# Low parts of five weight pieces of a feed-forward on GpSimd in place of VectorE

## The chip, the cores and the metric

The kernel runs on all 8 cores of one Trainium2 chip. Each core works on half of one of four sequences with a margin, and no core talks to another. The metric is the device time of the slowest core in microseconds.

## The reference, cut to what matters

The computation is a block of three parts: half a feed-forward part, an attention, and half the same feed-forward part again. The feed-forward part is itself a stack of two layers, each with a local attention (windows of 128 tokens, 8 heads of 64) and a gated projection:

```python
for l in range(DEPTH):                       # DEPTH = 2, inside _L0_ffn_ref
    x = _layer(x, wqkv[l], q_scale[l], k_scale[l], wo[l], ln_g[l], ln_b[l], w1[l], b1[l], w2[l], b2[l])
...
    x = x + o @ wo
    h = shift_token(x)
    h = (h - mu) / jnp.sqrt(var + 1e-05) * lg + lb
    h = h @ w1 + b1                          # 256 -> 2 x 682
    a, g = jnp.split(h, 2, axis=-1)
    x = x + (a * gelu(g)) @ w2 + b2          # 682 -> 256
...
x = x + 0.5 * _L0_ffn_ref(_layernorm(x), ...)
x = x + _L0_attn_ref(_layernorm(x), ...)
x = x + 0.5 * _L0_ffn_ref(_layernorm(x), ...)
```

## The kernel before, in words

**High and low parts.** Every product is made of numbers split in two: a high part, rounded by a copy to the matmul's type, and a low part, the number less its high part. A product is then three matmuls: high by high, low by high and high by low (lines 745 to 747). The weights are split on the chip as well.

**Weights.** A feed-forward block (`local_block`, run twice as "ffn1" and "ffn2") has two layers. The weights of a layer come in 13 pieces (`PIECES`, line 287): four for the attention's projection (128x768), two for its output (128x512), four for the first projection of the feed-forward (kind "1", 128x682: two halves of the columns by two of the rows) and three for the second (kind "2", 128x768, 128x512 and 128x256). A piece passes through three steps. SyncE loads it into one of three rooms (stage WD, line 705; one piece has a room of its own), as soon as the piece that was there before is split: it waits on `piece_split` (line 708). ScalarE copies it to its high part (stage WS, line 960, the copy is line 971). VectorE subtracts (line 1114) and counts up `piece_split`. TensorE waits on that count ahead of the first use of each kind, in every feed-forward stage (FA, FB, F2; lines 921 and 924) and at a layer's start (lines 874 and 911).

**Order of the work.** A planner's table by hand (`SCHEDULES`, lines 1381 and 1424 for the weights) gives each stage of each tile of 128 tokens a due time. `whole_plan` (line 364) sorts all stages by it, and every engine runs its share of the one sorted list, in that order. An engine's queue is in order: an instruction that waits holds all behind it.

The stages that matter here, for tile n: A1 (projection to queries, keys, values; VectorE reduces squares and turns them by the rope), AN (GpSimd: inverse norms, sum and scaling of keys, then of queries, lines 1294 to 1306), A2 (TensorE transposes these, ScalarE copies high parts, VectorE subtracts low parts, GpSimd copies keys, line 1316), S (scores in four blocks; VectorE reads a block's maximum at line 1170 and so frees the one bank for the next block), C and PV (attention), D1 and D2 (output projection), E1 (layer norm statistics: VectorE lines 1192 to 1195, GpSimd's small step in 1319 and 1321), EN and E2 (normalise, transpose), FA, FB, F2 (the feed-forward, by groups of up to two tiles; GpSimd makes the low parts of its activations at line 1328). X and XN are the layer norm ahead of the first block (GpSimd lines 1251 and 1253), RS scales rope tables (lines 1271 and 1276).

**The edge.** One tile is where a core's half begins. For it GpSimd multiplies by a mask: the kept half tile ahead of H (line 1288, needed by TensorE's transposes) and the shifted half of x ahead of E1 (line 1284). VectorE's E1 of that tile waits for the latter:

```python
wait_shifted(eng, n)
if edge_done.has((stage, n)):
    eng.wait_ge(edge_done.semaphore, edge_done.value((stage, n)))
eng.wait_ge(work.freed(("y", n)), work.turn(("y", n)))
eng.bn_stats(bn[:, 0, :], x_tok[:, t, 0:P])
```

The due times of the pieces in a block's first layer are:

```python
"weights": [("qkv", 0.215, 0.435), ("o", 0.684, 4.223), ("1", 1.781, 6.009), ("2", 3.056, 7.829)],    # ffn1
"weights": [("qkv", -0.053, 0.000), ("o", 4.586, 3.488), ("1", 5.557, 3.772), ("2", 7.997, 6.753)],   # ffn2
```

The first number of each is the first layer's, added to the first tile's turn (-0.044 and 1.934). So in ffn1 the pieces of kind "1" stand at 1.74, between AN of tile 0 and X of tile 3, and those of kind "2" at 3.02, behind A2 of tile 1 (2.91) and ahead of H of the edge tile (3.57) and AN of tile 2 (3.69). In ffn2 they stand at 7.50, between AN and A2 of one tile, and at 9.94, behind A2 of the last tile and ahead of E1 of the edge tile (9.95). These four places are called A, B (first block), C and D (second block) below.

## Time and profile before

| | |
|---|---|
| Time, median of 3 runs | 1077.91 us (1075.1 to 1078.69) |
| The profiled execution | 1079.74 us, span 1077.9 us on its slowest core |
| Spans of the cores | 1065.4 to 1077.9 us |
| TensorE busy | 81% of the span |
| VectorE, ScalarE, GpSimd busy | 61%, 51%, 40% |
| TensorE's mean granted clock | 0.877 of full speed |

Times in the profile are microseconds from the start of the span on the slowest core, unless marked ns. PE is TensorE's matmuls, PEld its weight loads, DVE is VectorE, ACT ScalarE, POOL GpSimd; L1114 is line 1114 of the kernel. In a timeline, a bracket holds the idle time ahead of an instruction and what released it. Consecutive like instructions stand in one row with their count.

### The profile page before, as it was taken

To read this page: it belongs to the slowest core of one execution; us is meant where nothing else is said; L and a number is where in the kernel's file an instruction comes from. 1 tells how busy PE (TensorE), PEld (TensorE's weight loads), DVE (VectorE), ACT (ScalarE), POOL (GpSimd) and SP (SyncE) were. 2 spreads that over 40 slices of the span, in tenths; PEclk is the share of its full clock that TensorE was granted. 3 is DMA by queue.
4 is the path that set the end of the run, shared out by engine and by line. 5 is a ranking of instruction groups with operands and counts; after the bars stand their busy time and mean duration, and the time that the engine had idled before them with its cause. 6 is when DMAs were issued, how large, how long until landed. Compare 5 with 4: busy or idle time off the path is not lost. (4 is left out here: it accounts for less than half of the span.)

```text
span 1077.9 us, 16837 instructions; the slowest of 8 cores (1065.4 to 1077.9 us)
## 1 busy us (share of the span) xinstructions
PE 869.9 (81%) x5841; PEld 734.6 (68%) x5841; DVE 654.1 (61%) x1847; ACT 544.5 (51%) x986; POOL 427.9 (40%) x620
## 2 busy tenths in 40 slices
PE   2668987988888988865777898996678888798996
PEld 2547876878777888765555555555567877678995
DVE  5777846665767553576877777006767446666242
ACT  3436555645655655333344666672546544465342
POOL 7575735445546422653211100007654134653121
PEclk9789988999999999977688999998789988777687
DMA  7110001000110003001000012100111110200000
GB/s 181 50 54 9 8 8 55 9 9 9 34 47 9 3 24 79 5 2 49 1 1 1 1 57 50 16 2 1 31 40 47 32 34 13 70 2 5 4 11 21
DMA packets 46980, 29.18 MB, mean 27 GB/s; under 512 B 29854, under 2 KB 42288, under 8 KB 46896
## 3 DMA queue, kind: packets, MB, share of 16 engines
q1 hardware_dynamic: 46896, 28.10, 9.8%
q8 instruction: 48, 0.79, 0.3%
q14 instruction: 36, 0.29, 0.1%
HBM read 25.73 MB, written 0.66 MB: 24 GB/s over the span
## 5 line engine op out<-in xcount | busy, mean ns | idle before, releaser
L1328 POOL TENSOR_TENSOR ffn_actT_lo<-ffn_act,ffn_actT_hi 128x256 fp32r<-128x256 f32 (+1 forms) x84 | 57.4, 692 | 145.5 <-ACT ffn_actT_hi L1060 145.2
L745 PE MATMUL ffn_work_ps<-ffn_hnT_hi,ffn_w_hi 128*128 128x256 f32 (+1 forms) x336 | 102.9, 306 | 14.1 <-DVE ffn_kA L1074 4.7
L1011 ACT ACTIVATE ffn_probs<-ffn_st_ps 128x512 f32<-128x512 f32 (+1 forms) x108 | 59.6, 558 | 85.5 <-PE ffn_st_ps L799 83.7
L747 PE MATMUL ffn_work_ps<-ffn_hnT_hi,ffn_w_lo 128*128 128x256 f32 (+1 forms) x336 | 100.9, 300 | 0.0
L2098 DVE CUSTOM_DVE_ANT_0 attn_s_ps<-attn_s_ps,attn_rough_mask 128x512 f32<-128x512 f32 (+3 forms) x160 | 91.4, 627 | 15.5 <-PE attn_s_ps L1751 15.3
L746 PE MATMUL ffn_work_ps<-ffn_hnT_lo,ffn_w_hi 128*128 128x256 f32 (+1 forms) x336 | 100.4, 299 | 0.0
L1296 POOL TENSOR_TENSOR ffn_inv<-ffn_inv,minus_half 128x8 f32<-128x8 f32 x53 | 88.9, 1678 | 4.4
L745 PE MATMUL ffn_work_ps<-ffn_wqkv_hi,ffn_hT_hi 128*128 128x512 f32 x160 | 77.3, 483 | 13.2 <-DVE ffn_kA L1074 7.1
L1734 PE MATMUL attn_st_ps<-attn_qT,attn_kT 128*128 128x256 f32 x288 | 78.3, 355 | 9.7 <-ACT attn_qT L1976 4.9
L774 PE MATMUL ffn_s_ps<-ffn_kA,ffn_qA 128*128 128x256 f32 (+1 forms) x208 | 50.3, 326 | 44.0 <-DVE ffn_top L1170 38.9
L1219 DVE SCALAR_TENSOR_TENSOR ffn_act<-ffn_work_ps,ffn_b,ffn_act 128x256 f32<-128x256 f32 (+1 forms) x84 | 38.6, 463 | 76.4 <-PE ffn_work_ps L747 46.6
L798 PE MATMUL ffn_st_ps<-ffn_qA,ffn_kA 128*128 128x256 f32 (+1 forms) x216 | 80.7, 375 | 0.0
L813 PE MATMUL ffn_o_ps<-ffn_v,ffn_probs 128*128 128x65 f32 x416 | 80.2, 283 | 0.0
L745 PEld LDWEIGHTS ffn_work_ps<-ffn_hnT_hi,ffn_w_hi 128*128 128x128 f32 x336 | 66.0, 196 | 17.9 <-issue 5.7
L1734 PEld LDWEIGHTS attn_st_ps<-attn_qT,attn_kT 128*128 128x128 f32 x288 | 53.9, 207 | 34.0 <-ACT attn_probs L1931 17.0
L1170 DVE CUSTOM_DVE_ANT_0 ffn_s_ps<-ffn_s_ps,band 128x256 f32<-128x256 f32 (+1 forms) x176 | 68.9, 432 | 12.0 <-PE ffn_s_ps L774 12.0
L1931 ACT ACTIVATE attn_probs<-attn_st_ps 128x512 f32<-128x512 f32 x96 | 55.2, 596 | 37.3 <-PE attn_st_ps L1743 24.6
L1751 PE MATMUL attn_s_ps<-attn_kT,attn_qT 128*128 128x512 f32 (+3 forms) x160 | 64.0, 454 | 12.4 <-DVE attn_top_of_block L2098 8.3
L811 PE MATMUL ffn_o_ps<-ffn_v,ffn_probs 128*128 128x65 f32 x368 | 72.3, 280 | 0.0
L746 PE MATMUL ffn_work_ps<-ffn_wqkv_lo,ffn_hT_hi 128*128 128x512 f32 x160 | 70.9, 443 | 0.0
L774 PEld LDWEIGHTS ffn_s_ps<-ffn_kA,ffn_qA 128*128 128x128 f32 x208 | 35.5, 211 | 51.7 <-issue 41.8
L1051 ACT ACTIVATE ffn_act<-ffn_work_ps,ffn_b 128x256 f32<-128x256 f32 (+1 forms) x84 | 38.1, 458 | 63.1 <-PE ffn_work_ps L747 41.1
(213 smaller groups left out, 2714.2 us busy)
## 6 DMA issues: line engine op xcount, KB each, us to landing
ffn_staged<-in_L_ffn_w SPq DMA_DIRECT2D x16, 341.0 KB, 3.4
ffn_staged<-in_L_ffn_wqkv SPq DMA_DIRECT2D x14, 384.0 KB, 4.8
ffn_rot<-in_rope_local SPq DMA_DIRECT2D x27, 128.0 KB, 3.6
ffn_staged<-in_L_ffn_wo SPq DMA_DIRECT2D x8, 256.0 KB, 3.8
ffn_x_shift<-x_tile SPq DMA_DIRECT2D x26, 63.5 KB
ffn_staged<-in_L_ffn_w SPq DMA_DIRECT2D x4, 384.0 KB, 4.7
x_tile<-in_L_attn_x SPq DMA_DIRECT2D x8, 128.0 KB, 7.1
ffn_staged<-in_L_ffn_w SPq DMA_DIRECT2D x4, 256.0 KB, 3.5
```

The costliest lines, as they stand in the source:

```text
L745: eng.matmul(out, ahi, bhi, start=(k == 0), stop=False)
L746: eng.matmul(out, ahi, blo, start=False, stop=False)
L747: last = eng.matmul(out, alo, bhi, start=False, stop=(k == len(parts) - 1))
L774: last = eng.matmul(out, qA[:, h, i % RQ, :], keys, start=True, stop=True)
L798: eng.matmul(out3, kA[:, h, a, :], queries(qA, h), start=False, stop=False)
L811: eng.matmul(out[:, m, :], probs[:, (j - 1) % 2, h, P:2 * P], v1[:, of_v(j - 1), h, :], start=True, stop=False)
L813: last = eng.matmul(out[:, m, :], probs[:, j % 2, h, 0:P], v1[:, of_v(j), h, :], start=starts(j), stop=True)
L1170: last = eng.tensor_tensor_reduce(rough, rough, band[:, keys], 1.0, MASKED, ALU.add, ALU.max, top[:, n % 2, h:h + 1])
L1296: chain.step(eng.tensor_tensor(inv[:, n % 2, mine], inv[:, n % 2, mine], c["minus_half"][:, mine], ALU.pow))
L1734: last = eng.matmul(bank[:, m * PT:(m + 1) * PT], kT[:, h // 2, j * P:(j + 1) * P], qT[:, h // 2, h % 2, n % 2, :], start=True, stop=not m ...
L1751: eng.matmul(bank[:, 0:tiles * P], qT[:, h // 2, h % 2, n % 2, t * P:(t + 1) * P], kT[:, h // 2, b * SW * P:(b * SW + tiles) * P], start=T ...
L2098: last = eng.tensor_tensor_reduce(keys, keys, mask, 1.0, MASKED, ALU.add, ALU.max, to)
```

## The change

In the first layer of each block, the low parts of five pieces are made by GpSimd in place of VectorE: the two pieces of the second half of the columns of the first projection, and all three of the second projection. They keep their places in the plan. GpSimd counts them on a semaphore of its own, and those who wait for pieces wait for both counts where any of GpSimd's are among them.

```diff
--- before.py
+++ after.py
@@ -292,6 +292,11 @@
     def pieces_until(layer, kind):
 
         return max(n for n, piece in enumerate(pieces) if piece[0:2] == (layer, kind)) + 1
+
+    def of_gpsimd(n):
+
+        layer, kind, i, _ = pieces[n]
+        return layer == 0 and (kind == "2" or (kind == "1" and i == 1))
 
 
 
@@ -496,7 +501,7 @@
             return counts.get(semaphore.num, 0)
 
         piece_in = [sem(f"piece_in{n}") for n in range(SLOTS + 1)]
-        piece_hi, piece_split = sem("piece_hi"), sem("piece_split")
+        piece_hi, piece_split, piece_split_2 = sem("piece_hi"), sem("piece_split"), sem("piece_split_2")
         scales_in, tables_in, rot_done_sem = sem("scales_in"), sem("tables_in"), sem("rot_done")
         rot_in = [sem(f"rot_in{t}") for t in range(FIRST, NT)]
         set_once = sem("set_once")
@@ -626,7 +631,14 @@
             edge_done = events(edge_sem, [item[:2] for item in plan if item[0] in ("H", "E1") and is_edge(item[1])])
 
             act_hi, act_lo = events(act_hi_sem, act_chunks), events(act_lo_sem, act_chunks)
-            splits, once = base(piece_split), base(set_once)
+            splits, splits_2, once = base(piece_split), base(piece_split_2), base(set_once)
+
+            def wait_split(engine, end):
+
+                theirs = sum(of_gpsimd(n) for n in range(end))
+                engine.wait_ge(piece_split, splits + end - theirs)
+                if theirs:
+                    engine.wait_ge(piece_split_2, splits_2 + theirs)
 
             def wait_for_room(engine):
 
@@ -705,7 +717,7 @@
                     if stage == "WD":
                         held = piece_before(n)
                         if held is not None:
-                            sp.wait_ge(piece_split, splits + held + 1)
+                            wait_split(sp, held + 1)
                         load_piece(n)
                     if stage == "RT":
 
@@ -871,7 +883,7 @@
                     if stage == "A1":
                         if starts(n):
 
-                            eng.wait_ge(piece_split, splits + pieces_until(layer_of(n), "qkv"))
+                            wait_split(eng, pieces_until(layer_of(n), "qkv"))
                         qkv(n)
                     if stage == "A2":
                         if n == 0:
@@ -908,7 +920,7 @@
                     if stage == "D2":
                         if starts(n) or not full(n - 1):
 
-                            eng.wait_ge(piece_split, splits + pieces_until(layer_of(n), "o"))
+                            wait_split(eng, pieces_until(layer_of(n), "o"))
 
                         eng.wait_ge(work.freed(("D1", n)), work.turn(("D1", n)))
                         product(work.fill(eng, ("y", n))[:, 0:D], [(oT_hi[:, k, :], oT_lo[:, k, :], wo_hi[:, k, :],
@@ -918,10 +930,10 @@
                         eng.wait_ge(hn_done.semaphore, hn_done.value(n))
                         transposes((stage, n), [hn[:, k * P:(k + 1) * P] for k in range(KD)])
                     if stage in ("FA", "FB"):
-                        eng.wait_ge(piece_split, splits + pieces_until(layer_of(groups[n][0]), "1"))
+                        wait_split(eng, pieces_until(layer_of(groups[n][0]), "1"))
                         feed_forward_in(n, CHUNKS[stage])
                     if stage == "F2":
-                        eng.wait_ge(piece_split, splits + pieces_until(layer_of(groups[n][0]), "2"))
+                        wait_split(eng, pieces_until(layer_of(groups[n][0]), "2"))
                         feed_forward_out(n)
                     yield
 
@@ -1108,7 +1120,7 @@
                         eng.scalar_tensor_tensor(out=x_tok[:, slot(n), :], in0=x_tok[:, slot(n), :], scalar=x_mv[:, 0:1],
                                                  in1=x_rstd[:, 0:1].to_broadcast([P, D]), op0=ALU.subtract,
                                                  op1=ALU.mult).then_inc(x_norm_sem, 1)
-                    if stage == "WS":
+                    if stage == "WS" and not of_gpsimd(n):
                         source, hi, lo = weights_in(n)
                         eng.wait_ge(piece_hi, base(piece_hi) + n + 1)
                         eng.tensor_tensor(lo, source, hi.bitcast(F32), ALU.subtract).then_inc(piece_split, 1)
@@ -1263,6 +1275,10 @@
                             last = eng.tensor_copy(kB[:, h, :, :].rearrange("p r k -> p (r k)"),
                                                    c["ident"][:, HD + h:HD + h + 1].to_broadcast([P, RQ * P]))
                         last.then_inc(set_once, 1)
+                    if stage == "WS" and of_gpsimd(n):
+                        source, hi, lo = weights_in(n)
+                        eng.wait_ge(piece_hi, base(piece_hi) + n + 1)
+                        eng.tensor_tensor(lo, source, hi.bitcast(F32), ALU.subtract).then_inc(piece_split_2, 1)
                     if stage == "RS":
 
                         layer, t = layer_of(n), slot(n)
@@ -1342,7 +1358,8 @@
             for n in range(SLOTS + 1):
                 signals.leave(piece_in[n], piece_count(max(m for m in range(len(pieces)) if of_slot(m) == n)))
             signals.leave(piece_hi, base(piece_hi) + len(pieces))
-            signals.leave(piece_split, splits + len(pieces))
+            signals.leave(piece_split, splits + sum(not of_gpsimd(n) for n in range(len(pieces))))
+            signals.leave(piece_split_2, splits_2 + sum(of_gpsimd(n) for n in range(len(pieces))))
             signals.leave(scales_in, base(scales_in) + 32)
             signals.leave(tables_in, base(tables_in) + 16 * TABLES)
             signals.leave(set_once, once + 3)
@@ -1358,7 +1375,7 @@
             part.banks_left = {"work": [work.last(n) for n in range(4)], "s": [sc.last(0)],
                                "st": [st.last(n) for n in range(2)], "o": [ov.last(0)]}
             part.qk_read = (work_ready, work.fills(("qk", end, 1)))
-            part.weights_split = (piece_split, splits + len(pieces))
+            part.weights_split = (piece_split, splits + sum(not of_gpsimd(n) for n in range(len(pieces))))
             part.attention_read = (work_ready, work.fills(("y", end)))
             part.ended = (work_ready, work.fills(("z", len(groups) - 1, len(groups[-1]) - 1)))
             part.x_written = {tile_of(n): (work.freed(("z", *place[n])), work.turn(("z", *place[n])))
```

## Rows read from the trace of the kernel before

**Rows 1.** The page, busy time, share of the span and instructions of TensorE

```profile
PE 869.9 (81%) x5841; PEld 734.6 (68%) x5841; DVE 654.1 (61%) x1847; ACT 544.5 (51%) x986; POOL 427.9 (40%) x620
```

**Rows 2.** Instructions of line 1114: duration ns min/median/max, first and last start us, forms

```profile
L1114 DVE TENSOR_TENSOR ffn_w_lo<-ffn_staged,ffn_w_hi x28: 415/863/1710, 26.5 to 981.4; 128x682 fp32r<-128x682 f32 x16, 128x768 fp32r<-128x768 f32 x4, 128x512 fp32r<-128x512 f32 x4, 128x256 fp32r<-128x256 f32 x4
```

**Rows 3.** GpSimd's groups, shapes kept apart: busy us, mean ns | idle before

```profile
L1300 POOL TENSOR_TENSOR ffn_room<-ffn_room 128x512 f32<-128x512 f32 x38 | 49.0, 1290 | 0.0
L1328 POOL TENSOR_TENSOR ffn_actT_lo<-ffn_act,ffn_actT_hi 128x256 fp32r<-128x256 f32 x60 | 43.5, 733 | 107.6 <-ACT ffn_actT_hi L1060 107.3
...
L1328 POOL TENSOR_TENSOR ffn_actT_lo<-ffn_act,ffn_actT_hi 128x128 fp32r<-128x128 f32 x10 | 4.6, 457 | 34.5 <-ACT ffn_actT_hi L1060 34.5
```

**Rows 4.** Timeline of VectorE, place B: start us, us, what, [idle before <-releaser]

```profile
52.37 1.90 DVE L1114 TENSOR_TENSOR ffn_w_lo<-ffn_staged,ffn_w_hi 128x768 fp32r<-128x768 f32 x3 [1.14 <-ACT ffn_w_hi L971]
...
54.57 0.68 DVE L1134 TENSOR_REDUCE ffn_ss<-ffn_squares 128x8 f32<-128x512 f32 x1
```

**Rows 5.** Timeline of VectorE, place D

```profile
828.39 1.90 DVE L1114 TENSOR_TENSOR ffn_w_lo<-ffn_staged,ffn_w_hi 128x768 fp32r<-128x768 f32 x3 [1.13 <-ACT ffn_w_hi L971]
830.20 0.29 DVE L1192 BATCH_NORM_STATS2 ffn_bn<-x_tile 128x6 f32<-128x128 f32 x1
...
833.19 0.14 DVE L1170 DVE_READ_ACCUMULATOR2_ANT ffn_top<- 128x1 f32 x1
```

**Rows 6.** Timeline of ScalarE, place A

```profile
30.69 0.77 ACT L971 ACTIVATE ffn_w_hi<-ffn_staged 128x682 fp32r<-128x682 f32 x1 [6.61 <-DMA ffn_staged<-in_L_ffn_w]
```

**Rows 7.** Timeline of GpSimd, place A

```profile
33.00 0.23 POOL L1251 TENSOR_SCALAR ffn_x_rstd<-ffn_x_mv 128x1 f32<-128x1 f32 x1 [3.92 <-DVE ffn_x_mv L1105]
...
37.15 0.25 POOL L1294 TENSOR_SCALAR ffn_inv<-ffn_ss 128x8 f32<-128x8 f32 x1 [1.15 <-DVE ffn_ss L1134]
```

**Rows 8.** Timeline of GpSimd, place B

```profile
51.09 0.61 POOL L1288 TENSOR_SCALAR ffn_x_kept<-x_tile,edge_keep 128x128 f32<-128x128 f32 x1
55.34 0.24 POOL L1294 TENSOR_SCALAR ffn_inv<-ffn_ss 128x8 f32<-128x8 f32 x1 [3.64 <-DVE ffn_ss L1134]
...
63.06 1.04 POOL L1306 TENSOR_TENSOR ffn_qk_tok<-ffn_room,ffn_inv 128x512 f32<-128x512 f32 x1
```

**Rows 9.** Timeline of TensorE, place B

```profile
64.20 1.94 PE L753 MATMUL ffn_work_ps<-ident,ffn_qk_tok 128*128 128x128 f32 x8 [0.51 <-POOL ffn_qk_tok L1306]
```

**Rows 10.** Timeline of ScalarE, place C

```profile
787.84 0.77 ACT L971 ACTIVATE ffn_w_hi<-ffn_staged 128x682 fp32r<-128x682 f32 x1 [4.68 <-DMA ffn_staged<-in_L_ffn_w]
```

**Rows 11.** Timeline of GpSimd, place C

```profile
790.59 0.60 POOL L1316 CAST ffn_kB<-ffn_kA 64x512 fp32r<-64x512 f32 x1 [5.03 <-ACT ffn_kA L957]
```

**Rows 12.** Timeline of GpSimd, place D

```profile
827.11 0.60 POOL L1284 TENSOR_SCALAR ffn_x_shift<-ffn_x_shift,edge_keep 32x128 f32<-32x128 f32 x1
831.01 0.24 POOL L1319 TENSOR_SCALAR ffn_rstd<-ffn_mv 128x1 f32<-128x1 f32 x1 [3.29 <-DVE ffn_mv L1195]
```

**Rows 13.** Timeline of TensorE, place D

```profile
833.88 0.40 PE L774 MATMUL ffn_s_ps<-ffn_kA,ffn_qA 128*128 128x256 f32 x2
834.12 0.28 PE L745 MATMUL ffn_work_ps<-ffn_wo_hi,ffn_oT_hi 128*128 128x256 f32 x1
```

**Rows 14.** Busy us of PE, PEld, DVE, ACT, POOL, then PEclk, by stretch

```profile
804.10:807.50 3.40, 3.40 (x17) 3.40 (x17) 1.38 (x6) 0.84 (x2) 0.00 (x0) 0.51 0.00 0
...
831.40:846.00 14.60, 14.55 (x131) 14.19 (x129) 7.93 (x32) 7.61 (x17) 3.08 (x7) 1.00 0.24 77
```

**Rows 15.** Timeline of TensorE, the second block, one tile before place D

```profile
802.48 0.48 PE L774 MATMUL ffn_s_ps<-ffn_kA,ffn_qA 128*128 128x256 f32 x2 [1.73 <-DVE ffn_top L1170]
802.79 0.33 PE L811 MATMUL ffn_o_ps<-ffn_v,ffn_probs 128*128 128x65 f32 x2
```

**Rows 16.** Timeline of VectorE, place C

```profile
783.80 3.27 DVE L1114 TENSOR_TENSOR ffn_w_lo<-ffn_staged,ffn_w_hi 128x682 fp32r<-128x682 f32 x3
...
789.43 0.43 DVE L1170 CUSTOM_DVE_ANT_0 ffn_s_ps<-ffn_s_ps,band 128x256 f32<-128x256 f32 x1
```

## Prediction

> **What bounds the kernel now.** I read the page's busy shares first: TensorE is busy 81% of the span [rows 1], so the end is set by TensorE's work plus the time in which it stands still. A step on another engine counts only where TensorE waits for it in the end. Then the instructions of the moved line, for their cost on VectorE [rows 2], and GpSimd's groups with shapes kept apart, for what the same subtraction costs there [rows 3]. Last the timelines of the engines around the four places where the moved instructions stand, two in each feed-forward block: for each place the reader is to see what GpSimd does there now, what stands behind the new instructions in its queue, and who waits for that.
>
> **The price of one instruction.** Per block five subtractions leave VectorE: two 128x682 (0.86 us each on VectorE when undisturbed, median of [rows 2]), and 128x768, 128x512 and 128x256, together 1.90 us [rows 4, 5]. GpSimd makes the same kind of subtraction of 128x128 in 0.457 us and of 128x256 in 0.733, and an addition of 128x512 in 1.290 [rows 3]. A line through the outer two rises 0.00217 us an element: 128x682 takes 1.66 us and 128x768 1.85 (estimates from those rows). The three of the second projection then take 1.85 + 1.29 + 0.73 = 3.87 us on GpSimd for 1.90 on VectorE. Lower end: VectorE's own 1.90. Upper end: VectorE's longest took 1.71 us for a usual 0.86 beside GpSimd's work [rows 2]; were GpSimd's drawn out by as much (0.85 each), the three would take 6.4. I take 3.87, since those rows are nearest in operation and engine.
>
> **Place A, first block, first projection (26 to 37 us).** The pieces that stay on VectorE come first; what ends last is the fourth piece, whose high part waits 6.61 us for its transfer [rows 6]. That load waits for the first piece, which stays on VectorE, so the transfer does not move. ScalarE then finishes the high part at 31.46, GpSimd subtracts until 31.46 + 1.66 = 33.1 and goes on with its small normalisation step, which now starts at 33.00 [rows 7]. Behind it GpSimd has 1.15 us of idle time before 37.15 [rows 7], which takes up 0.1 us, and even an instruction drawn out by 0.85. VectorE is freed, but its next work waits for ScalarE's copies, which stand behind that same high part. Cost 0; lower bound -0.9, all of the fourth piece's time on VectorE.
>
> **Place B, first block, second projection (51 to 66 us).** This is the first charge. In GpSimd's queue the three subtractions stand behind a copy of keys and ahead of two steps: the kept half tile (0.61 us, now at 51.09) and the normalisation of the next tile's queries, which starts at 55.34 [rows 8]. They can start when the high part is there, at 52.37, when VectorE starts now [rows 4]. So GpSimd is busy to 52.37 + 3.87 = 56.24, with the kept half tile to 56.85, and the normalisation starts 56.85 - 55.34 = 1.5 us late. It runs without a gap to 63.06 + 1.04 = 64.10, and TensorE, which had waited 0.51 us for exactly that, starts the transposes at 64.20 [rows 8, 9]. All of 1.5 us arrives at TensorE. VectorE gains at most 0.5 us there (it would reduce the squares when ScalarE has them, not at 54.57 [rows 4]); GpSimd then is later than VectorE, so the gain is worth nothing. Bounds: -0.5 if GpSimd is as quick as VectorE (then its pieces end at 54.3 and the half tile at 54.9, before 55.34), +4.0 with the drawn-out price.
>
> **Place C, second block, first projection (784 to 793 us).** As A: the fourth high part waits 4.68 us for its transfer and ends at 788.61 [rows 10]. GpSimd has nothing until its key copy at 790.59, after 5.03 us idle [rows 11]; both subtractions fit (788.65 + 1.66 = 790.3). Cost 0, bounds -0.9 as in A to +0.6 (drawn out, to 791.2).
>
> **Place D, second block, second projection (826 to 836 us).** The second charge, and a new wait. GpSimd's plan has the three subtractions just ahead of the edge correction of the shifted half of x, which now runs at 827.11 and is done long before it is needed [rows 12]. VectorE's layer norm of that tile waits for the correction; it starts at 830.20 [rows 5]. After the change: high part there at 828.39, subtractions to 832.26, correction of 0.60 to 832.86, VectorE's statistics at 832.9, 2.7 us late. VectorE's queue is in order, and behind the statistics stand, in turn, a low part, the normalisation (GpSimd's small step that starts at 831.01 [rows 12] lies between and moves with it) and the reading of a block of scores, which now ends at 833.19 + 0.14 = 833.33 [rows 5]. TensorE may not write the next scores before that; it does so at 833.88, in a run without idle time [rows 13]. Read at 836.0 and seen 0.1 us later, it starts at 836.1: 2.2 us late, and the output projection behind it as well. From 831.4 to 846 TensorE is busy 14.55 of 14.60 us at the full clock [rows 14]: nothing there takes the delay back. Bounds: +0.2 (GpSimd as quick as VectorE: pieces at 830.3, correction at 830.9, statistics 0.7 late, of which 0.55 us is slack), +4.7 (drawn out).
>
> **The clock.** A stop has a second price. Elsewhere in this block TensorE started at 802.48 after 1.73 us idle, and from 804.1 to 807.5 it was granted 0.51, the lower of its two levels, while busy all 3.40 us [rows 14, 15]: work that takes 1.7 us at the upper level, so 1.7 us lost. The new stop in D is 2.2 us, in a run at full clock. The ends are 0 and 1.7; I take 0.8, as one stop of like length shows such a stretch and nothing shows that each must. The Trainium skill (TensorE: Matmul & The Clock Gate, What's actually happening) says that the array's clock is halved when TensorE has been idle and restored when it has been busy; that speaks against this change, and by it the sum would have 1.7 in place of 0.8; the trace agrees at 802.48.
>
> **Waits added.** Each feed-forward stage of TensorE waits on two semaphores for one: 14 groups of tokens (eight in the first block, six in the second) by three stages, with the attention projections of the second layers 46 waits. Nearest price: behind equal score products the next group starts 0.24 us later with two waits ahead of it and 0.31 with four [rows 13, 15], 0.035 each, so 0 to 1.6 us; I take 0.3, since most stand where TensorE has other waits. SyncE's loads of the next pieces wait for GpSimd's parts: about 2 us later than now (56.24 for 54.27 in B), with the rope tables behind them; those weights are for the second layer and the tables for later tiles, so nothing waits.
>
> **Sum.** 0 + 1.5 + 0 + 2.2 + 0.8 + 0.3 = 4.8 us. The profiled execution took 1079.74 us (span 1077.9), 1.8 above the median of the runs; added to the median of 1077.91 it gives **1082.7 us**, 0.45% slower. A delay at TensorE stays to the end, as its queue is in order and later waits are for work that itself follows from TensorE.
>
> **Rivals.** *Absorbed*: only one of the two places counts, because a later wait of TensorE had slack to give, or because the stop merely shifts a stretch of low clock. Then 1.5 or 2.2 us, 1079.4 to 1080.1, no change by measurement (a difference under 0.3%, 3.2 us, can't be told from none here). For it: TensorE idles 19% of the span; against it: those waits follow TensorE's own work.
> *VectorE's queue is the bound in C* (faster): there the four pieces hold VectorE from 783.80, the first two for 0.86 + 1.71 us, and the reading of scores behind them starts only at 789.43 [rows 16]; with two pieces gone it could start at 786.4, 3.0 us earlier. If TensorE's next tile hung on that reading, the change would win 3.0 us in C, and it decides the sign if B and D cost less than that: with these at their lower ends 1077.9 - 3.0 - 0.5 + 0.2 = 1074.6. For it: VectorE stands idle between the pieces, with the scores ready. Against it: ScalarE's copies for the next tile, behind the fourth high part at 788.61 [rows 10], don't wait for the reading.
> *Both stops cost the clock*: the lower level for 3.4 us behind B also (1.7) and behind D (1.7), with the waits at their upper end (1.6): 1.5 + 2.2 + 3.4 + 1.6 = 8.7, 1086.6.
>
> **How the numbers follow.** Forecast (two stops, with or without one stretch of lower clock, 3.5 to 6.5 us) 0.52; absorbed 0.27; faster 0.08; both with the clock 0.13. The range runs from 1077.5, which takes in most of the absorbed case with the scatter of the runs, to 1087.0, above the last rival; it leaves out the faster rival and the prices drawn out at both places. Faster by over 0.3% gets 0.07 (most of that rival), slower 0.59 (the forecast, most of the costly case, less what of the forecast falls under 3.2 us), the rest 0.34.
>
> **What would show it.** In the changed profile GpSimd should show ten new subtractions, of about 1.7 us for 128x682 and 1.85, 1.3 and 0.73 for the others. The normalisation at 55.34 should start near 56.9, TensorE's transposes of 64.20 near 65.7 with a longer wait for GpSimd; VectorE's statistics of 830.20 should name the edge correction as releaser with some 2.6 us idle, and TensorE should have a new idle gap of about 2 us before the scores of 833.88, perhaps with a lower granted clock after it. The prediction is wrong if GpSimd's three end within 2 us, if the scores at 833.88 show no gap, or if both gaps are there and the span is no longer.

## The result and the profile after

The changed kernel took 1081.22 us (median of 22 runs) against 1075.19 us for the kernel before on the same chip (22 runs): a ratio of 1.0069, interval [1.0052, 1.0086], so some 7 us or 0.7% slower. The ratio is of fast runs alone; the two medians, which lie 6.0 us apart, hold some slower runs as well. Run a second time beside three of the experiments, it gave 1.0054 [1.0031, 1.0077], some 6 us. The profiled execution below took 1090.74 us; its slowest core, number 2, and core 3 had a mean granted clock of 0.882 where the six others had 0.898 to 0.908, so the span of 1089.0 us is not the measure of the change, while the order of events on core 2 is the same as on core 6. Its place B also came 1.7 us later than in the rows of before; what counts is a wait, or the distance between two rows.

Two kinds of numbers carry the comparison. The first are rows. The second is a shift: every core's 986 ScalarE instructions are matched with the same ones of the kernel before, start by start, and I read how much the difference grows across a place. It compares one profiled execution of each kernel. Between 120 and 550 us of the program the core that moves most differs by 7 to 17 us, depending on the run; across a short place the shift is sharp. For the change it grows by **1.5 us across B on all eight cores**, by 0 across A, by 0 across C except on cores 2 and 3 (2.1 us), by **2.4 to 2.5 us across D on five cores** (3.6 on core 0, 5.2 on cores 2 and 3), and by a further 1.0 to 5.2 us (mean 3.2) from 845 to 900 us.

The page of the changed kernel, busy times, share of the span and instructions:

```profile
PE 866.5 (80%) x5841; PEld 729.0 (67%) x5841; DVE 651.2 (60%) x1837; ACT 544.6 (50%) x986; POOL 441.2 (41%) x630
```

Ten instructions have gone from VectorE to GpSimd [rows 1]; TensorE's work is the same. GpSimd's groups of the moved line, shapes kept apart (busy us, mean ns | idle before):

```profile
L1281 POOL TENSOR_TENSOR ffn_w_lo<-ffn_staged,ffn_w_hi 128x682 fp32r<-128x682 f32 x4 | 5.6, 1394 | 6.7 <-ACT ffn_w_hi L983 6.7
L1281 POOL TENSOR_TENSOR ffn_w_lo<-ffn_staged,ffn_w_hi 128x768 fp32r<-128x768 f32 x2 | 3.6, 1821 | 2.6 <-ACT ffn_w_hi L983 2.6
L1281 POOL TENSOR_TENSOR ffn_w_lo<-ffn_staged,ffn_w_hi 128x512 fp32r<-128x512 f32 x2 | 2.5, 1274 | 0.0
L1281 POOL TENSOR_TENSOR ffn_w_lo<-ffn_staged,ffn_w_hi 128x256 fp32r<-128x256 f32 x2 | 1.5, 730 | 0.0
```

Places A and C, timeline of GpSimd in the changed kernel. The normalisation behind the subtraction still waits 1.21 us for VectorE, and the key copy still waits 0.50 us for ScalarE [rows 7, 11]: the subtractions lie in idle time.

```profile
33.16 1.40 POOL L1281 TENSOR_TENSOR ffn_w_lo<-ffn_staged,ffn_w_hi 128x682 fp32r<-128x682 f32 x1 [1.31 <-ACT ffn_w_hi L983]
...
38.84 0.25 POOL L1310 TENSOR_SCALAR ffn_inv<-ffn_ss 128x8 f32<-128x8 f32 x1 [1.21 <-DVE ffn_ss L1146]
...
797.94 0.60 POOL L1332 CAST ffn_kB<-ffn_kA 64x512 fp32r<-64x512 f32 x1 [0.50 <-ACT ffn_kA L969]
```

Place B, timeline of GpSimd, then of TensorE:

```profile
54.10 3.73 POOL L1281 TENSOR_TENSOR ffn_w_lo<-ffn_staged,ffn_w_hi 128x768 fp32r<-128x768 f32 x3 [1.32 <-ACT ffn_w_hi L983]
57.81 0.63 POOL L1304 TENSOR_SCALAR ffn_x_kept<-x_tile,edge_keep 128x128 f32<-128x128 f32 x1
58.51 0.24 POOL L1310 TENSOR_SCALAR ffn_inv<-ffn_ss 128x8 f32<-128x8 f32 x1
...
66.26 1.04 POOL L1322 TENSOR_TENSOR ffn_qk_tok<-ffn_room,ffn_inv 128x512 f32<-128x512 f32 x1
```

```profile
67.41 1.94 PE L765 MATMUL ffn_work_ps<-ident,ffn_qk_tok 128*128 128x128 f32 x8 [2.37 <-POOL ffn_qk_tok L1322]
```

The normalisation no longer waits 3.64 us for VectorE [rows 8]: it stands right behind the half tile, which stands behind the subtractions, and from there to 66.26 there is no gap. TensorE's wait for its result has grown from 0.51 [rows 9] to 2.37 us.

Place D, timelines of GpSimd, VectorE and TensorE:

```profile
839.77 3.74 POOL L1281 TENSOR_TENSOR ffn_w_lo<-ffn_staged,ffn_w_hi 128x768 fp32r<-128x768 f32 x3 [1.31 <-ACT ffn_w_hi L983]
843.49 0.60 POOL L1300 TENSOR_SCALAR ffn_x_shift<-ffn_x_shift,edge_keep 32x128 f32<-32x128 f32 x1
```

```profile
844.18 0.29 DVE L1204 BATCH_NORM_STATS2 ffn_bn<-x_tile 128x6 f32<-128x128 f32 x1 [5.59 <-issue]
...
847.18 0.14 DVE L1182 DVE_READ_ACCUMULATOR2_ANT ffn_top<- 128x1 f32 x1
```

```profile
845.32 0.30 PE L811 MATMUL ffn_st_ps<-ffn_qB,ffn_kB 128*128 128x256 f32 x1
847.47 0.53 PE L786 MATMUL ffn_s_ps<-ffn_kA,ffn_qA 128*128 128x256 f32 x2 [1.84 <-DVE ffn_top L1182]
```

The edge correction ends at 843.49 + 0.60 = 844.09, VectorE's statistics start at 844.18 after 5.59 us idle, and the reading of the scores, which ended ahead of TensorE's need before [rows 5, 13], now ends at 847.32: TensorE has a gap of 1.84 us that was not there. Core 2 was granted only 0.58 to 0.81 of the clock from 840 to 862 us. On core 6, at 1.00 from 834 to 858 us, VectorE's statistics start after the same 5.59 us, and the gap is 1.92 us:

```profile
836.73 0.48 PE L786 MATMUL ffn_s_ps<-ffn_kA,ffn_qA 128*128 128x256 f32 x2 [1.92 <-DVE ffn_top L1182]
```

### The profile page after: what moved, and what is told of

Read it like the earlier page. It is cut to its first block and busy times, and to the rows that moved or that the text cites. A ratio compares the mean times of both kernels' runs of the same rounds, so it can differ in the third digit from the quotient of the medians.

```text
span 1089.0 us, 16913 instructions; the slowest of 8 cores (1067.2 to 1089.0 us)
## 1 busy us (share of the span) xinstructions
PE 866.5 (80%) x5841; PEld 729.0 (67%) x5841; DVE 651.2 (60%) x1837; ACT 544.6 (50%) x986; POOL 441.2 (41%) x630
## 5 line engine op out<-in xcount | busy, mean ns | idle before, releaser
L825 PE MATMUL ffn_o_ps<-ffn_v,ffn_probs 128*128 128x65 f32 x416 | 82.3, 289 | 0.0
L823 PE MATMUL ffn_o_ps<-ffn_v,ffn_probs 128*128 128x65 f32 x368 | 74.1, 285 | 0.0
L1948 ACT ACTIVATE attn_probs<-attn_st_ps 128x512 f32<-128x512 f32 x96 | 55.2, 596 | 37.4 <-PE attn_st_ps L1760 24.7
L1332 POOL CAST ffn_kB<-ffn_kA 64x512 fp32r<-64x512 f32 x54 | 32.8, 609 | 92.4 <-ACT ffn_kA L969 92.2
```

The lines of the kernel that those rows point to most:

```text
L823: eng.matmul(out[:, m, :], probs[:, (j - 1) % 2, h, P:2 * P], v1[:, of_v(j - 1), h, :], start=True, stop=False)
L825: last = eng.matmul(out[:, m, :], probs[:, j % 2, h, 0:P], v1[:, of_v(j), h, :], start=starts(j), stop=True)
```

## The experiments

Eleven kernels ran, each in five rounds, in three groups, each with one chip and the runs of the kernel before in common: D undone to waits only; later, both kernels with waits once, and the change again; the last three of the table. The interval of one ratio is wide (0.2 to 0.4%), since the clock differs from run to run. So I also compare at equal clock: each run lists the span and the granted clock of every core; with the mean of a die's four cores as one point (dies under 0.88 left out) and one slope for all kernels of a group (377, 509 and 460 us for a whole unit of clock), a kernel's distance from the kernel before has an error of 0.4 to 0.5 us. It leaves out what a kernel loses by a lower mean clock.

| kernel | ratio [95%] | us over before at equal clock | shift across B | shift across D (median) | 845 to 900 us (mean) |
|---|---|---|---|---|---|
| change, again | 1.0054 [1.0031, 1.0077] | 6.1 | 1.5 | 2.4 | 2.9 |
| D undone | 1.0058 [1.0028, 1.0088] | 3.6 | 1.5 | 0.3 | 0.5 |
| B undone | 1.0069 [1.0038, 1.0100] | 4.8 | 0.0 | 3.5 | 1.7 |
| first projection only | 1.0029 [0.9991, 1.0066] | 2.4 | 0.0 | 0.3 | 1.0 |
| waits only | 1.0031 [0.9994, 1.0069] | 2.4 | 0.0 | 0.3 | 0.9 |
| later | 1.0014 [0.9984, 1.0044] | 2.5 | -0.3 | 1.8 | 0.4 |
| second waits once | 1.0053 [1.0019, 1.0087] | 5.1 | 1.5 | 2.4 | 2.5 |
| later, all waits once | 1.0009 [0.9981, 1.0036] | -0.1 | -0.3 | 0.3 | 0.0 |
| TensorE kept busy in D | 1.0087 [1.0056, 1.0119] | 7.7 | 1.5 | 3.9 | 4.1 |
| subtractions twice | 1.0157 [1.0115, 1.0199] | 13.5 | 5.5 | 8.6 | 1.1 |
| three waits, no GpSimd | 1.0026 [1.0000, 1.0052] | 2.5 | 0.0 | 0.3 | 0.7 |

A median across D of 1.8 or 3.5 us mixes cores: a stretch of lower clock falls inside D on some of them and adds 1.1 to 3.4 us there, also in kernels without the stop (at most 3.6 on single cores of "D undone", 3.5 of "waits only").

**D undone.** The pieces of the second block's second projection stay on VectorE:

```diff
-        return layer == 0 and (kind == "2" or (kind == "1" and i == 1))
+        return layer == 0 and ((kind == "2" and phase == "ffn1") or (kind == "1" and i == 1))
```

> Only the second block's three pieces of the second projection go back to VectorE; the rest of the change stays. Two stops on GpSimd's queue (theory): B keeps its 1.5 us, D is gone with what followed it, so the time is some 1.5 us over the kernel before (ratio 1.0014) in place of 1.0069, and VectorE's statistics in D start right behind its own pieces. Waits added (rival): nearly all 46 stay, so if they carry the loss the ratio stays near 1.006.

**B undone.** The same with "ffn2" for "ffn1".

> Only the first block's three pieces of the second projection go back to VectorE. Two stops (theory): B's 1.5 us are gone, TensorE's transposes there wait for GpSimd about 0.5 us as before; D keeps 2.4 us and the stretches of lower clock behind it, some 2.6, so the ratio is about 1.0047. Waits added (rival): ratio near 1.006, as with the whole change.

**First projection only.** GpSimd keeps one piece of each block's first projection:

```diff
-        return layer == 0 and (kind == "2" or (kind == "1" and i == 1))
+        return layer == 0 and kind == "1" and i == 1
```

> Only the two pieces of the first projection (places A and C) go to GpSimd, in both blocks. Theory: both are covered, ratio 1.000 (0 to +0.3 us), the first tile's transposes and those behind C start as in the kernel before. Rival, GpSimd's reads hold up VectorE or the added waits cost: ratio 1.0015 or more, with VectorE's instructions beside them drawn out.

**Waits only.** All subtractions stay on VectorE; those of the five pieces are counted on the second semaphore:

```diff
-                    if stage == "WS" and not of_gpsimd(n):
+                    if stage == "WS":
...
-.then_inc(piece_split, 1)
+.then_inc(piece_split_2 if of_gpsimd(n) else piece_split, 1)
```

> No piece moves: VectorE makes all low parts as before, but counts the five on the second semaphore, so all added waits are there and nothing else. Theory: 0.3 us or less, ratio 1.0003. Rival, the added waits carry a good part of the loss: 1.6 us or more, ratio 1.0015 or more.

The two stops come apart cleanly. Timeline of TensorE at B on core 6, first with D undone, then with B undone:

```profile
66.83 1.94 PE L765 MATMUL ffn_work_ps<-ident,ffn_qk_tok 128*128 128x128 f32 x8 [2.38 <-POOL ffn_qk_tok L1322]
```

```profile
66.62 1.94 PE L765 MATMUL ffn_work_ps<-ident,ffn_qk_tok 128*128 128x128 f32 x8 [0.51 <-POOL ffn_qk_tok L1322]
```

Timeline of VectorE at D on core 2, in the same order; without the stop the statistics wait for nothing:

```profile
836.70 0.29 DVE L1204 BATCH_NORM_STATS2 ffn_bn<-x_tile 128x6 f32<-128x128 f32 x1
```

```profile
836.57 0.29 DVE L1204 BATCH_NORM_STATS2 ffn_bn<-x_tile 128x6 f32<-128x128 f32 x1 [5.59 <-issue]
```

What I had not expected stands in the other two kernels. Both were to equal the kernel before, and both stand 2.4 us over it at equal clock. Matching TensorE's instructions as ScalarE's were, 28 of them are the first product of a half stage of the feed-forward's first projection (token transposes by first weights). In the kernel with the waits alone eight of these start later behind the product ahead of them by 0.15 to 0.16 us (median over the cores), one by 0.11, and one by 0.06 (in the later runs by 0.13); nearly all others by nothing.

The ratios of these four runs were no clean test. D undone was to give 1.0014 and gave 1.0058, with an interval that leaves 1.0014 out; B undone was to give 1.0047 and gave 1.0069; the intervals of the other two take in 1.000. So the 2.4 us, which speak for the rival with costly waits (1.6 us or more), rest on the comparison at equal clock. There the terms add up: B's 1.5 and the 2.4 of the waits make 3.9 where D undone shows 3.6, and D's 2.4 and the 2.4 of the waits make 4.8 where B undone shows 4.8.

**Later.** GpSimd holds the three pieces of the second projection until it has made the normalisation of tile 2 (first block) or the last small step of the edge tile (second block):

```diff
                     if stage == "WS" and of_gpsimd(n):
-                        source, hi, lo = weights_in(n)
-                        eng.wait_ge(piece_hi, base(piece_hi) + n + 1)
-                        eng.tensor_tensor(lo, source, hi.bitcast(F32), ALU.subtract).then_inc(piece_split_2, 1)
+                        late.append(n)
+                    if stage == "WS" and of_gpsimd(n) and pieces[n][1] == "1":
+                        split_late()
...
+                    if (stage, n) == (("E1", 1) if second else ("AN", 2)):
+                        split_late()
```

> GpSimd keeps its five subtractions, but takes the three of kind 2 later: behind the normalisation AN of tile 2 in the first block, behind E1 of the edge tile in the second. Everything else is the changed kernel, its 46 added waits too. Theory (the place in GpSimd's queue makes the two stops): the stops of +1.5 us (56 us) and +2.2 to 2.4 us (835 us) vanish on all cores, and what is left is what the kernel with the waits alone shows: on cores at equal granted clock about 2.3 us over the kernel before, ratio 1.002. Rival (the stops come from the second semaphore or from GpSimd's load at large, wherever its subtractions stand): both stops stay and the ratio stays near that of the change, 1.0069.

Timeline of GpSimd at B on core 6: the same three subtractions take the same 3.74 us, but behind the normalisation, which waits for VectorE again. Nothing waits for them there.

```profile
57.46 0.24 POOL L1319 TENSOR_SCALAR ffn_inv<-ffn_ss 128x8 f32<-128x8 f32 x1 [3.28 <-DVE ffn_ss L1146]
...
65.19 1.04 POOL L1331 TENSOR_TENSOR ffn_qk_tok<-ffn_room,ffn_inv 128x512 f32<-128x512 f32 x1
66.19 3.74 POOL L1264 TENSOR_TENSOR ffn_w_lo<-ffn_staged,ffn_w_hi 128x768 fp32r<-128x768 f32 x3
```

B now gains 0.3 us, as the normalisation waits 3.28 us for VectorE's squares, not 3.64 [rows 8]. At D VectorE's statistics wait 0.55 us (core 2), not 5.59, and TensorE has no gap ahead of the scores on any core. What is left, 2.5 us, is what the waits alone show.

**Second waits once.** An engine waits on the second semaphore only where the count it asks for has risen:

```diff
-                if theirs:
+                if theirs > seen[1]:
+                    seen[1] = theirs
                     engine.wait_ge(piece_split_2, splits_2 + theirs)
```

> The changed kernel, but an engine waits on the second semaphore only where the count it asks for has risen: TensorE twice in a block in place of at every feed-forward group and weight change of all layers. Theory A (each further wait in front of a feed-forward-in group delays TensorE by the 0.15 us that the runs with the waits alone show in front of about nine of them): 1.4 us less than the change, up to 2.3, so a ratio of 1.005 to 1.006 against the kernel before, and the first product of those groups starts again as soon after the product ahead of it as in the kernel before. Theory B (the waits are hidden, the change costs only its two stops and the clock): no difference to the change, 1.0069. In both the two stops stay at +1.5 and +2.2 us.

Only the two such waits that stay still delay their product, by 0.13 and 0.155 us. The time fell by 1.0 us at equal clock, with an error of up to half of that: more than nothing, and 1.4 is within the error.

**Later, all waits once.** Both edits, and the same rule for the first semaphore.

> Both of the others together, and the same for the first semaphore: GpSimd takes the three subtractions of kind 2 later, and an engine waits on either semaphore only where its count has risen. If the stops and the waits are all that the change costs, this one is not slower than the kernel before; as waits that the kernel before already had are gone too, it should be faster by up to 1.4 us (0.15 us in front of some nine groups): ratio 0.9985 to 1.000. If it is still 0.3% slower or more, something else of the change costs time (GpSimd's work beside VectorE's, or the clock by itself).

Within the error, all of the change's cost is gone with five subtractions in each block still on GpSimd. So GpSimd's work beside VectorE's, as such, costs nothing that these runs can see. Against the kernel "later", dropping waits on both semaphores gave back 2.6 us (2.5 to -0.1), where dropping those on the second, with the stops in place, gave back 1.0; only 0.3 of the difference is seen at TensorE (below), the rest is open. The kernel does not beat the kernel before: the waits that that kernel had give back only 0.05 us each (six products).

**Change, again.**

> The changed kernel once more, as it is, beside the three others on the same chip. The sum of the terms measured so far (waits 2.3, stop in the first block 1.0 to 1.5, stop in the second 2.2, at equal granted clock) is 5.5 to 6.0 us, and with the clock that the first comparison showed 7.4: ratio 1.0052 to 1.0070.

It came out at 6.1 us at equal clock, where B's 1.5, D's 2.4 and the 2.4 of the waits make 6.3.

**Three waits, no GpSimd.** The kernel before, with this line of TensorE's stages three times in place of once (and the one for the second projection too):

```diff
                         eng.wait_ge(piece_split, splits + pieces_until(layer_of(groups[n][0]), "1"))
+                        eng.wait_ge(piece_split, splits + pieces_until(layer_of(groups[n][0]), "1"))
+                        eng.wait_ge(piece_split, splits + pieces_until(layer_of(groups[n][0]), "1"))
```

> The kernel before, without any subtraction on GpSimd, but TensorE waits three times in place of once on the one semaphore in front of each feed-forward stage, always for the same count. It measures a satisfied wait by itself. If each added wait costs TensorE 0.155 us where it is not waiting for anything else, as the gaps in the runs with a second semaphore show for some nine groups, two of them cost 0.31 us there: 2.8 to 3.1 us in all, ratio 1.003. If what costs time is the second semaphore (its first wait or its other counts) and not the wait instruction, or if a repeated wait falls away, the ratio is 1.000.

The same place in four kernels, timeline of TensorE on core 0, the score products and the first product behind them: the kernel before, the change, three waits, and later with all waits once:

```profile
403.76 0.48 PE L774 MATMUL ffn_s_ps<-ffn_kA,ffn_qA 128*128 128x256 f32 x2
404.15 0.36 PE L745 MATMUL ffn_work_ps<-ffn_hnT_hi,ffn_w_hi 128*128 128x256 f32 x1
```

```profile
401.99 0.48 PE L786 MATMUL ffn_s_ps<-ffn_kA,ffn_qA 128*128 128x256 f32 x2
402.54 0.36 PE L757 MATMUL ffn_work_ps<-ffn_hnT_hi,ffn_w_hi 128*128 128x256 f32 x1
```

```profile
401.38 0.48 PE L774 MATMUL ffn_s_ps<-ffn_kA,ffn_qA 128*128 128x256 f32 x2
401.93 0.36 PE L745 MATMUL ffn_work_ps<-ffn_hnT_hi,ffn_w_hi 128*128 128x256 f32 x1
```

```profile
405.06 0.48 PE L792 MATMUL ffn_s_ps<-ffn_kA,ffn_qA 128*128 128x256 f32 x2
405.41 0.38 PE L763 MATMUL ffn_work_ps<-ffn_hnT_hi,ffn_w_hi 128*128 128x256 f32 x1
```

From score products to first product it is 0.39 us before, 0.55 with a second semaphore, 0.55 with two further waits on the first one, and 0.35 with neither wait. So it is the further wait that costs, whichever semaphore it names. Two of them cost here no more than one (my expectation of 0.31 us fell); whether a repeated wait is dropped on the way to the chip, these runs don't tell.

**Subtractions twice.** GpSimd makes each low part of the second projection twice:

```diff
+                        if pieces[n][1] == "2":
+                            chain.step(eng.tensor_tensor(lo, source, hi.bitcast(F32), ALU.subtract))
+                            chain.wait()
                         eng.tensor_tensor(lo, source, hi.bitcast(F32), ALU.subtract).then_inc(piece_split_2, 1)
```

> The changed kernel, but GpSimd makes each of the three low parts of kind 2 twice, one after the other, so that the load in front of the normalisation in the first block and of the edge tile in the second is doubled. Theory (GpSimd's queue is what ends both stops): each stop grows by the 3.7 us that three subtractions take on GpSimd and a little for the order between them, so +5.2 us in place of +1.5 at 56 us and +6.0 in place of +2.3 at 835 us; 7.4 us more than the change in all, ratio 1.012 to 1.014. Rival (something else ends the stops, as VectorE's statistics or the copies of ScalarE): less than half of that.

B grew by 4.0 us to 5.5, on every core: that the load in GpSimd's queue ends this stop is shown. D grew by 6.2 on every core, more than the load. VectorE's statistics waited 9.62 us for 5.59 (core 2, timelines of VectorE and TensorE), the load's 4.0. I put the rest down to the clock: the score products that take 0.48 us at the upper level took 0.77 here, and on cores 1, 3 and 5, where TensorE came into this stop at the full clock and stood still for 6.0 us, it fell to 0.50 for 6.8 us around the stop's end (841.5 to 848.3 on core 1; the scores start at 843.20). The time, 1.0157, is over the 1.012 to 1.014 expected, which lie inside its interval.

```profile
838.45 0.29 DVE L1204 BATCH_NORM_STATS2 ffn_bn<-x_tile 128x6 f32<-128x128 f32 x1 [9.62 <-issue]
```

```profile
841.74 0.77 PE L786 MATMUL ffn_s_ps<-ffn_kA,ffn_qA 128*128 128x256 f32 x2 [3.86 <-DVE ffn_top L1182]
```

**TensorE kept busy in D.** 17 matmuls of constants stand ahead of the scores that wait:

```diff
+                        if second and (n, part[0]) == (5, 1):
+                            keep_running(eng, c, work.fill(eng, ("y", 2)), 17)
                         scores(n, part[0])
```

> The changed kernel, and TensorE runs 17 matmuls of constants (128x256 in bf16, 0.11 us each at the full clock) into a free bank ahead of the scores that the stop in the second block's first layer makes it wait for, so that it is busy through the stop's 1.9 us. What this adds is work that nobody reads. In the runs with the stop the stretch of 30 us behind it grew by another 1.5 to 3 us on most cores, in which the granted clock stood longer at the lower level. Theory A (TensorE's idle time in the stop is what the clock later answers): the stop's own +2.3 us stays, the further growth up to 885 us goes, and the time is 1.5 to 2 us under that of the change, ratio 1.004. Theory B (the clock answers the idle time that the stretch itself has, a wait of 2 us for ScalarE at 870 us that is there in the kernel before too, and the stop only shifts its moment): the growth stays and the ratio is that of the change, 1.0054 to 1.0069.

This asks where the growth from 845 to 900 us comes from. On cores 0, 2, 3 and 5 the constants ran at the full clock and filled the stop (core 0; the scores start at 837.18 without a gap):

```profile
835.17 2.03 PE L45 MATMUL ffn_work_ps<-band_bf,ident_bf 128*128 128x256 bf16 x17
```

The view by stretches (us, TensorE's busy time, then PEclk, DMA share and GB/s), for the kernel before and the change on core 6, and for this kernel on core 0:

```profile
842.00:858.00 16.00, 13.83 (x126) 1.00 0.02 5
858.00:866.00 8.00, 7.26 (x65) 1.00 0.13 40
866.00:874.00 8.00, 6.29 (x47) 0.81 0.48 145
874.00:882.00 8.00, 7.82 (x66) 0.98 0.10 25
```

```profile
842.00:858.00 16.00, 13.84 (x126) 1.00 0.01 4
858.00:866.00 8.00, 5.93 (x53) 1.00 0.38 116
866.00:874.00 8.00, 7.63 (x38) 0.53 0.27 69
874.00:882.00 8.00, 8.00 (x60) 0.83 0.10 25
```

```profile
858.00:866.00 8.00, 6.39 (x56) 1.00 0.38 102
866.00:874.00 8.00, 6.29 (x31) 0.56 0.30 83
874.00:882.00 8.00, 8.00 (x57) 0.80 0.10 25
```

The lower level is half the upper one, so a stretch of 8 us at a mean of 0.53 held 2 x 0.47 x 8 = 7.5 us of it. The change has 7.5 + 2.7 = 10.2 us of low clock here, the kernel before 3.0 + 0.3 = 3.4, and with TensorE kept busy it is still 7.0 + 3.2 = 10.2. Summed in the same way over stretches of 4 us from 854 to 882 and averaged over the cores, it is 3.9 us before, 10.5 in the change run again, 10.2 with the second waits once, 9.7 here, 3.2 with D undone, 3.7 with later and all waits once, and about 5 to 6 in the four other kernels without the stop; but 6.8 with B undone and 4.7 with the doubled stop. So theory A falls: on cores 0, 2, 3 and 5 the shift across D stayed at the stop's 2.3 us or so, TensorE was busy through it, and the growth behind it was 2.9 to 6.5 us. (On the other four the constants themselves ran at the lower level and made D 5.3 to 5.5 us long.) The time came out above both theories, at 1.0087 and 7.7 us at equal clock.

Theory B, that the stop only shifts the moment at which TensorE comes to its own later wait, can be held against the kept traces. In every kernel TensorE waits for ScalarE some 30 us behind D (863.34 us on core 3 before), on most cores for 1.6 to 2.1 us. I took the time from the end of the last low stretch, around D, to the start of that wait, and how long the clock was low at or next behind the wait (cores 2 and 3 of the change's first run left out):

| from the last low stretch to the wait | low clock, kernels without the stop | low clock, kernels with the stop |
|---|---|---|
| 26.4 us | 3.4 us on 5 of 5 cores | 3.4 us on 2 of 2 |
| 28.0 us | 6.8 us on 6 of 6 | 6.8 us on 8 of 9 |
| 30.1 to 30.4 us | 3.4 us on 33 of 45, longer on 12, seven of them after a wait over 2.1 us | none |
| 32.3 to 32.7 us | none | 10.2 us on 18 of 19 |

The 19 cores of the last line are those on which TensorE stood still in D. In the second line the last low stretch was longer, and cores with the stop and without it show the same. So the length goes with the moment. The doubled stop fits as well (24.7 to 24.9 us, low for 6.8 us on seven of eight cores). The kernel with TensorE kept busy fits on the four cores with the stop filled (32.3 us, low for 10.2 us), not on its other four (28.4 us, also 10.2), and on all eight its wait was longer, 2.2 to 3.2 us. This is a comparison across cores: no run moved that moment alone, and why the moment matters is open.

## Why the prediction was right, and where not

It forecast 1082.7 us and slower by 4.8; 1081.22 was measured, beside a kernel before that was 2.7 us under the median shown ahead of the prediction, so the difference is the measure: the two comparisons gave 7.4 and about 6. That 1082.7 lies within 1.5 us of the time is luck, as a start that was too high covers a difference that was too small. The two charges that made up most of the sum came as told; of the two small terms one was too small, and the other stood in the wrong place.

- **The price on GpSimd**: 3.87 us was forecast for the three of the second projection, 3.73 and 3.74 were measured. For 128x682 the line through [rows 3] gave 1.66, and it took 1.39: cheaper per element than 128x512 (2.04 ns for 2.49). Nothing hung on it, as both places had room.
- **Places A and C, cost 0**: right; shift 0 (cores 2 and 3 at C apart), and the waits behind are still there. The rival in which VectorE's queue bounds C falls with it: no core gained there.
- **Place B, 1.5 us**: measured 1.5 on every core, with the late normalisation, the unbroken run on GpSimd and TensorE's longer wait, in that order. D undone keeps it, B undone and later remove it.
- **Place D, 2.2 us**: measured 2.4 to 2.5 on the cores at the full clock, through the edge correction, VectorE's statistics and the reading of the scores, as forecast. The statistics' wait was 5.59 us, not some 2.6: the 1.90 us of subtractions and the 1.13 us of waiting ahead of them [rows 5] had left VectorE too. The profile names no releaser for it ("issue"); that it is the correction follows from the times, and from "later". D undone removes it, and later does by only moving the subtractions behind the edge tile's E1.
- **Waits added, 0.3 us of at most 1.6**: the first step that failed. The price of 0.035 us, read from two groups of rows with different numbers of waits [rows 13, 15], was four times too low: 0.155 us for a second wait, at eight places, and 0.11 and 0.06 to 0.13 at two more, which is up to 8 x 0.155 + 0.24 = 1.5 us seen at TensorE. Four kernels without a stop stand 2.4 to 2.5 us over the kernel before, with 0.4 to 0.5 of error; the 0.9 between, two errors wide, is not placed. What held is that most of the 46 waits are covered; which ones are not had been left open.
- **The clock, 0.8 us right behind D**: the second step that failed, in its place. Behind D the clock stayed at 1.00 until 866 us (core 6), 30 us behind the stop. The low stretch that grew is the one there, by 6.6 us (10.5 for 3.9), which is up to 3.3 us of TensorE's time; the shift from 845 to 900 us grew by 2.5 to 3.2 where kernels without the stop show 0 to 1.0, so about 2 us in the profiled executions. Over all runs less is left: the dies counted for the change run again had a mean granted clock of 0.9022, the kernel before 0.9035, which at 509 us for a whole unit is 0.7 us, with an error of 0.4. So the size may have been right; the reason was not, as the kept-busy kernel and the table above speak for the moment of a later wait and not for the stop's idle time. The passage of the Trainium skill that the prediction cited (TensorE: Matmul & The Clock Gate, What's actually happening) also says that the chip's watching of activity runs free of the program, so that the moment of a change of clock varies. The trace agrees as far as cores of one kernel differ: with the waits alone, the low stretch at that wait lasted 3.4 us on five cores, 6.8 on two and 10.2 on one.

At equal clock the parts, 1.5 + 2.4 + 2.4 = 6.3 us, match the 6.1 measured; with the 0.7 of the clock they make 7.0, between the two comparisons. The rival that both stops cost the clock, 8.7, was too high: behind B the shift did not grow.

## What to carry to other kernels

An instruction moved to an idle engine costs what stands behind it in that engine's queue: the same three subtractions cost 1.5 us in one block and 2.4 in the other ahead of a step that TensorE needs, and nothing behind it. Moving the place in the queue is an edit to try ahead of moving the work back. A semaphore split in two adds a wait to everyone who waited on the one; let each engine wait for a count only once, and price such a wait where the bounding engine has no other reason to stand.

## What the hardware showed that I had not expected

- A further wait that was long satisfied delayed TensorE's next product by 0.155 us (0.39 to 0.55 us between starts); taking the remaining wait away as well gave back only 0.05 us at six such places, and two further waits on one semaphore cost as much as one.
- GpSimd's subtraction took 1.39 us for 128x682, but 1.27 for 128x512 and 1.82 for 128x768: not on one line.
- A stop of 1.92 us at TensorE left the clock at 1.00 (core 6); towards the end of one of 6.0 us it fell to the lower level, for 6.8 us (core 1, doubled stop). A low stretch 30 us behind the short stop grew from 3.9 to 10.5 us on average, and did so as well when TensorE was given work in the stop. Its length went with the moment at which TensorE came to a later wait, with the stop and without it; why is open.
